# The routing of a mixture-of-experts block: the threshold search moved beside the first expert tiles, and the slot one-hots shared by VectorE and ScalarE

**Profile.** One profiled execution on the slowest core, in us unless ns is written; L12 is line 12 of the kernel. 1 busy time (PEld: TensorE's weight loads), 2 busy tenths in 40 slices (PEclk: granted clock), 3 DMA queues, 4 the chain that ended last, 5 costly groups with the idle time before them and its releaser, 6 DMA issues.

```text
span 3199.2 us, 38052 instructions
## 1 busy us (share of the span) xinstructions
PE 2576.5 (81%) x12731; PEld 1591.3 (50%) x12731; DVE 2519.0 (79%) x2798; ACT 1902.9 (59%) x3691; POOL 2264.1 (71%) x1412
## 2 busy tenths in 40 slices
PE   5688887888888888877888888888875464999998
PEld 3344444444444444444444444444432353888887
DVE  1499999999999999999999999999999644222222
ACT  0577677776777777776777777777764001433433
POOL 0377788887878787887888878888877692444443
PEclk8889898888999899998899999999986676999999
DMA  2334444554544444444555444444442101666663
GB/s 92 91 92 99 99 114 114 115 125 107 116 100 99 99 99 99 99 118 109 116 120 117 112 99 99 99 99 99 114 96 64 72 1 39 219 210 210 212 213 116
DMA packets 165465, 361.09 MB, mean 113 GB/s; under 512 B 18353, under 2 KB 89593, under 8 KB 157848
## 3 DMA queue, kind: packets, MB, share of 16 engines
q1 hardware_dynamic: 152504, 329.59, 41.0%
q0 software_dynamic: 12768, 29.08, 2.7%
HBM read 293.86 MB, written 69.30 MB: 114 GB/s over the span
## 4 chain that ended last, share of the span: by engine, by line
PE 38%; DVE 32%; issue 13%; ACT 11%; POOL 4%; DMA 1%; SPq 0%; DVEq 0%; POOLq 0%; ACTq 0%
DVE arena L1280 14%; DVE arena L1271 11%; PE banks L1191 7%; PE banks L1175 5%; PE banks L925 4%; PE banks L888 4%; POOL arena L612 3%; PE banks L1180 3%; PE banks L954 2%; PE banks L916 2%; PE banks L907 2%; ACT banks L662 2%; ACT arena L669 1%; DVE arena L1309 1%; DVE arena L1254 1%
## 5 line engine op out<-in xcount | busy, mean ns | idle before, releaser
L485 POOL TENSOR_TENSOR arena<-arena 128x1576 f32<-128x1576 f32 x384 | 1245.0, 3258 | 285.6 <-DVE arena L1280 285.6
L1280 DVE TENSOR_TENSOR_SCAN arena<-banks,arena 128x788 f32<-128x788 f32 x768 | 1359.6, 1789 | 58.1 <-ACT banks L662 19.9
L662 ACT ACTIVATE banks<-arena,neg_a 128x392 f32<-128x392 f32 x1536 | 842.2, 581 | 420.3 <-DVE arena L1280 411.2
L1271 DVE TENSOR_TENSOR arena<-arena,banks 128x1576 f32<-128x1576 f32 x384 | 681.0, 1773 | 30.3 <-DMA arena<-delta_du_scratch 19.6
L954 PE MATMUL banks<-arena,gather_q 128*32 128x394 f32 x3072 | 379.0, 569 | 0.3 <-POOL arena L485 0.3
L1521 DVE TENSOR_TENSOR arena<-banks,arena 128x384 f32<-128x384 f32 x57 | 31.8, 557 | 384.1 <-PE banks L1191 384.1
L630 POOL DMA_INDIRECT out_tokens<-arena x114 | 115.2, 1011 | 280.5 <-DVE arena L1527 263.1
L888 PE MATMUL banks<-wtok,arena 128*99 128x192 f32 x1536 | 264.5, 330 | 49.1 <-ACT arena L729 44.3
L907 PE MATMUL banks<-arena,v_lo 128*128 128x394 f32 x768 | 291.7, 523 | 2.8 <-DVE logits L1303 1.3
L888 PEld LDWEIGHTS banks<-wtok,arena 128*99 128x99 f32 x1536 | 249.2, 167 | 81.2 <-ACT arena L729 65.6
L669 ACT ACTIVATE arena<-arena 99x192 f32<-99x192 f32 x384 | 178.8, 536 | 125.8 <-POOL arena L479 121.7
(11 more groups left out here) (210 smaller groups left out, 4306.2 us busy)
## 6 DMA issues: line engine op xcount, KB each, us to landing
arena<-delta_du_scratch SPq DMA_DIRECT2D x384, 394.0 KB, 11.2
arena<-in_w_pack SPq DMA_DIRECT2D x57, 1155.0 KB
delta_du_scratch<-arena SPq DMA_DIRECT2D x96, 394.0 KB, 3.2
arena<-in_x SPq DMA_DIRECT2D x32, 1176.0 KB, 15.5
rows_scratch<-arena SPq DMA_DIRECT2D x32, 297.0 KB
rows_scratch<-arena SPq DMA_DIRECT2D x32, 294.0 KB
arena<-in_b SPq DMA_DIRECT2D x57, 96.0 KB
arena<-in_conv_w SPq DMA_DIRECT2D x1, 2304.0 KB, 9.2
```

The costliest lines, as they stand in the source:

```text
L485: pool.tensor_tensor(v[:, :, :], v[:, :, :], c_rep[r][:, u % NG].unsqueeze(1).to_broadcast([P, NQ, N2]), ALU.mult).then_inc(s_mulp, 1)
L662: ins = act.activation(o, d, ACT.Exp, scale=neg_a[:, c:c + 1])
L1271: dve.tensor_tensor(hb[u % BUFS][:, :, :], rep[m][:, :, 1, :], ps_b[:, 0:N2].unsqueeze(1).to_broadcast([P, NQ, N2]), ALU.mult).then_inc(s_ ...
L1280: dve.tensor_tensor_scan(v, decay[k % 2], v, 0.0, ALU.mult, ALU.add).then_inc(s_scan, 1)
```

**Old kernel.**

| what | value |
|---|---|
| measured time, median of 3 (lowest to highest) | 3194.55 us (3191.55 to 3195.04) |
| the profiled execution's own time; its span | 3200.91 us; 3199.2 us |
| busy share of the span: TensorE, VectorE, ScalarE, GpSimd | 81%, 79%, 59%, 71% |
| start of the slot one-hots (GpSimd, line 612) | 2526.05 us |
| slot numbers ready (VectorE, line 1469) | 2645.51 us |
| one search step on the chain, from line 1477 to the next one's | 2.87 us at first, 2.70 us later |
| a ScalarE pass 114 wide (line 839), alone | 278 ns |
| first transpose of tile 0; first product of the second matrix | 2693.95 us; 2710.60 us |
| period of one tile afterwards (line 1175 to line 1175) | 8.57 us |
| end of the last product; end of the span | 3186.31 us; 3199.2 us |

**Task.**

```python
probs = jax.nn.softmax(xf @ switch_w + switch_b, axis=-1)
prob_max = jnp.max(probs, axis=-1)
routes = jnp.argmax(probs, axis=-1)
sort_idx = jnp.lexsort((-prob_max, routes))     # within an expert, by falling probability
...
keep = rank < capacity
h = jax.nn.gelu(jnp.einsum('ecd,edf->ecf', buf[:E], w1) + b1[:, None, :], approximate=False)
o = jnp.einsum('ecf,efd->ecd', h, w2) + b2[:, None, :]
y = jnp.where(keep[:, None], o[routes, dest_c], xf)
out = y * prob_max[:, None]                     # and the residual is added
```

**Patch.**

- The high one-hots leave GpSimd. For the first four columns of each group VectorE makes both halves (eight small instructions, as many as before); for the other four ScalarE makes them as relu(v - v·|i - d|), with one Abs and two Relu for each column.
- The first 15 counts of the search, the count of ties, and the gate transposes leave their place ahead of the tiles: TensorE takes two of them before tile 0 and one each in the midst of a tile's first product, after it, and after its second product, until all are done. The counts and the matrix `same` are bf16.
- VectorE adds the bias to a tile's raw output into a ring of 12 (`raw`), four tiles of them between search steps; the gates are applied later (`finish`), up to two tiles after each raw tile. The rows gathered are a ring of 12 too, six of them cleared before and six after the first gathers.
- The last two hidden parts of a tile share one bank, with the 64-row products in another order and one more wait in front of the last. The other bank now serves the search.

```diff
+            for t in range(GROUPS):                       # ScalarE
+                need(act, s_slotmm, t - 1)
+                for j in range(BY_DVE, GROUP):            # BY_DVE = 4, GROUP = 8
+                    ins = act.activation(hot_abs[t % 2][:, j - BY_DVE, :], iota[:, 0:SC], ACT.Abs, bias=dhin[:, c:c + 1])
+                ins.then_inc(s_hotabs, 1)
+                act.wait_ge(s_hotabs, t + 1)
+                for j in range(BY_DVE, GROUP):
+                    act.activation(hi_hot[t % 2][:, j, 0, :], v, ACT.Relu, scale=idw[:, c:c + 1], bias=idp[:, c:c + 1])
+                    ins = act.activation(hi_hot[t % 2][:, j, 1, :], v, ACT.Relu, scale=probn[:, c:c + 1], bias=prob[:, c:c + 1])
+                ins.then_inc(s_hotid, 1)
...
-            for t in range(GROUPS):                       # GpSimd
-                for j in range(GROUP):
-                    ins = pool.tensor_scalar(hi_hot[t % 2][:, j, 0, :], iota[:, 0:SC], dhi[:, c:c + 1], idw[:, c:c + 1], ALU.is_equal,
-                                             ALU.mult)
...
-                for j in range(GROUP):                    # VectorE, one_hots(t)
+                for j in range(BY_DVE):
+                    dve.tensor_scalar(hi_hot[t % 2][:, j, 0, :], iota[:, 0:SC], dhi[:, k:k + 1], idp[:, k:k + 1], ALU.is_equal,
+                                      ALU.mult)
                     ins = dve.tensor_scalar(hi_hot[t % 2][:, j, 1, :], iota[:, 0:SC], dhi[:, k:k + 1], prob[:, k:k + 1],
                                             ALU.is_equal, ALU.mult)
...
                 for f in range(KF):                       # TensorE, hidden(k)
-                    pe.matmul(hidden_part(k, f), wp[g][:, f * P:(f + 1) * P], x[:, 0, :], start=(f not in (2, 3)),
+                    pe.matmul(hidden_part(k, f), wp[g][:, f * P:(f + 1) * P], x[:, 0, :], start=(f not in (2, 3, 5)),
                               stop=False, skip_group_check=True)
-                for f in range(KF):
+                count()
+                for f in (4, 1, 0, 3, 2, 5):
+                    if f == 5:
+                        pe.wait_ge(s_m1a, k + 1)
                     mm = pe.matmul(hidden_part(k, f), wp[g][v, c:c + P], x[v, 1, :], start=False, stop=True,
                                    skip_group_check=True)
+                    if f == 4:
+                        mm.then_inc(s_m1a, 1)
...
-            pe.wait_ge(s_gate, 1)
+            count()
+            count()
             tile_t(0)
             hidden(0)
+            count()
             tile_t(1)
             for k in range(TILES):
                 if k + 1 < TILES:
                     hidden(k + 1)
+                    count()
                 if k + 2 < TILES:
                     tile_t(k + 2)
                 expert_out(k)
+                count()
...
+            def between(t):                               # VectorE, in the search
+                if t >= 6 and t % 3 == 0:
+                    raw(done[0])
+                    done[0] += 1
...
-            for k in range(TILES):
-                kept_input(k)
-                finish(k)
+            ready = 0
+            for k in range(done[0], TILES):
+                raw(k)
+                for _ in range(2):
+                    if ready < k:
+                        finish(ready)
+                        ready += 1
+            for k in range(ready, TILES):
+                finish(k)
```

More of the change, by code:

```diff
@@ L54 @@
 GRING = 4
-RING = 6
-ORING = 4
+RING = 12
+CLEARED = 6
 SC = SLOTS // P
@@ L62 @@
 GROUPS = COLS // GROUP
+BY_DVE = GROUP // 2
 EPS = 1e-5
@@ L74 @@
 R_CONSTS = 7
-S_CONSTS = R_CONSTS + 10 + RING
+S_CONSTS = R_CONSTS + 11 + CLEARED
 FIRST, LAST = slice(0, COLS - 4), slice(COLS - 4, COLS)
@@ L181, in build @@
         grow = [carve(P, 2, 2 * DIM) for _ in range(RING)]
-        assert at[0] <= ob_at, (at[0], ob_at)
+        mo = [carve(P, 2, DIM) for _ in range(RING)]
+        mo_end = at[0]
         at[0] = ob_at
+        assert CLEARED * 4 * DIM <= at[0]
         lo_hot = [carve(H0, GROUP, P) for _ in range(2)]
@@ L187, in build @@
         assert at[0] <= spv_at, (at[0], spv_at)
-        at[0] = ob_at
-        mo = [carve(P, 2, DIM) for _ in range(ORING)]
-        mt = [carve(P, 2, DIM) for _ in range(ORING)]
         at[0] = spv_at
@@ L197, in build @@
         place = carve(H0, E, COLS)
-        exv, prob, rsum, vmax, absent, rank_t, destf, dlo, dhi, idw, iota, one_cols = (carve(H0, COLS) for _ in range(12))
+        assert at[0] >= mo_end, (at[0], mo_end)
+        exv, prob, rsum, vmax, absent, rank_t, destf, dlo, dhi, idw, iota, one_cols, dhin, probn, idp = (carve(H0, COLS) for _ in range(15))
+        hot_abs = [carve(H0, GROUP - BY_DVE, SC) for _ in range(2)]
         desti, dlo_i, dhi_i = (carve(H0, COLS).bitcast(I32) for _ in range(3))
@@ L216, in build @@
         prob_t = carve(SC, P)
-        same = carve(SC, SC)
-        earlier = carve(SC, SC)
+        same = carve(SC, SC // 2).bitcast(BF16)
+        earlier = carve(SC, SC // 2).bitcast(BF16)
         ways = carve(SC, WAYS)
@@ L221, in build @@
         over = carve(SC, WAYS, P)
-        cnt = carve(SC, WAYS)
+        cnt = carve(SC, WAYS // 2).bitcast(BF16)
         best = carve(SC, WAYS)
@@ L248, in build @@
         ps_s = pb[5]
-        ps_x = pb[6]
         ps_t = pb[7]
         ps_hid = (pb[0:2], pb[2:4])
-        ps_last = pb[4:6]
+        ps_last = pb[4]
         ps_out = pb[6]
@@ L331, in build @@
         s_hotid = sem("ids_by_one_hot_ready")
+        s_hotabs = sem("one_hot_distances_ready")
         s_slotmm = sem("slot_products_done")
@@ L342, in build @@
         s_w = [sem(f"expert_weights_landed{i}") for i in range(GRING)]
+        s_clear = sem("row_buffers_cleared")
         s_gat = [sem(f"rows_gathered{i}") for i in range(RING)]
@@ L345, in build @@
         s_mtc = sem("tile_transposes_copied")
+        s_m1a = sem("hidden_part_4_done")
         s_m1 = sem("hidden_product_done")
@@ L351, in build @@
         s_mo = sem("tile_rows_ready")
-        s_put = [sem(f"tile_rows_stored{i}") for i in range(ORING)]
+        s_put = [sem(f"tile_rows_stored{i}") for i in range(RING)]
         CLEAR = 5
@@ L372, in hidden_part @@
                 return ps_hid[r][f % 2][:, f // 2 * TS:(f // 2 + 1) * TS]
-            return ps_last[f - 4][:, r * TS:(r + 1) * TS]
+            return ps_last[:, (f - 4) * TS:(f - 3) * TS]
         block = ctx.enter_context(nc.Block())
@@ L455, in _ @@
                 sp.wait_ge(s_stored[r], 16 * PAIRS)
-            for r in range(ORING):
-                sp.wait_ge(s_put[r], 32 * ((TILES + ORING - 1 - r) // ORING))
+            for r in range(RING):
+                sp.wait_ge(s_put[r], 32 * ((TILES + RING - 1 - r) // RING))
         @block.gpsimd
@@ L529, in slot_consts @@
                           allow_small_or_imprecise_dtypes=True).then_inc(s_pool1, 1)
+                pool.iota(idp.rearrange("p (b f) -> p b f", f=2), [[-L, IMAGES], [-HSTEP, 2]], base=NOBODY, channel_multiplier=-1,
+                          allow_small_or_imprecise_dtypes=True).then_inc(s_pool1, 1)
                 pool.iota(iota, [[1, P]], base=0, channel_multiplier=0, allow_small_or_imprecise_dtypes=True).then_inc(s_pool1, 1)
@@ L535, in slot_consts @@
                 pool.iota(column_p, [[0, 1]], base=0, channel_multiplier=1, allow_small_or_imprecise_dtypes=True).then_inc(s_pool1, 1)
-                for r in range(RING):
+                for r in range(CLEARED):
                     pool.memset(grow[r], 0.0).then_inc(s_pool1, 1)
@@ L602, in _ @@
             last_token = pool.to_reg(TOK - 1)
-            for t in range(GROUPS):
[L606 to L609, removed]
-                for j in range(GROUP):
-                    c = t * GROUP + j
-                    ins = pool.tensor_scalar(hi_hot[t % 2][:, j, 0, :], iota[:, 0:SC], dhi[:, c:c + 1], idw[:, c:c + 1], ALU.is_equal,
-                                             ALU.mult)
-                ins.then_inc(s_hotid, 1)
             def gather(k):
@@ L625, in put @@
             def put(k):
-                r = k % ORING
+                r = k % RING
                 pool.wait_ge(s_mo, k + 1)
@@ L635, in _ @@
             pool.wait_ge(s_stored[1], 16 * PAIRS)
-            for k in range(RING):
+            for k in range(CLEARED):
+                gather(k)
+            for k in range(CLEARED, RING):
+                pool.memset(grow[k], 0.0).then_inc(s_clear, 1)
+            pool.wait_ge(s_clear, RING - CLEARED)
+            for k in range(CLEARED, RING):
                 gather(k)
@@ L834, in _ @@
             router_exp(LAST, 2)
+            for t in range(GROUPS):
+                if t == 0:
+                    act.wait_ge(s_pool1, S_CONSTS)
+                    act.wait_ge(s_dest, 1)
+                need(act, s_slotmm, t - 1)
+                for j in range(BY_DVE, GROUP):
+                    c = t * GROUP + j
+                    ins = act.activation(hot_abs[t % 2][:, j - BY_DVE, :], iota[:, 0:SC], ACT.Abs, bias=dhin[:, c:c + 1])
```

(87 more changed lines are left out.)

**After the run.** New time over old: 0.9781, so faster.

The changed kernel takes 3124.01 us (3123.04 to 3125.05, four runs); the kernel before took 3194.53 us beside it (3191.55 to 3195.04). The ratio is 0.9781, with a 95% interval of 0.9766 to 0.9795: 70.5 us less. The two profiled spans differ by 75.9 us, 3199.2 to 3123.3: the profiled execution of the kernel before (3200.91 us) was 6.4 us above its median, that of the changed kernel (3125.05 us) 1.0 us.

A forecast was written before the change was run, and what follows sets the result against it. Behind the untouched main loop, one-hots (limited by GpSimd), search and 57 tiles (later ones bound by TensorE) ran one after the other. The terms 53 + 39 - 9 - 2 gave 81 us less, 3114 us, range 3092 to 3150.

The forecast's parts named there:

- GpSimd was the limit of the one-hots: Slot one-hots before the change: GpSimd busy 112.62 of 120.05 us, at 890 ns a column, hardly any idle time.
- All three engines would land near 3.5 us a group of eight columns, 53 us less: Slot one-hots: VectorE about 3.4 us, ScalarE up to 3.3, TensorE 3.4 a group; stage 67 us, 53 less.
- The allowance for a slow start of that stretch: Slot one-hots: slow first groups, before TensorE holds the higher clock, were included in the 67 us for the stage.
- TensorE would hold the higher clock: Slot one-hots: TensorE, no longer starved, holds the higher clock after the first groups; estimated 3.4 us a group at full clock.
- The 5.72 us that the forecast gave to a group at half clock: Slot one-hots, in the slower case: TensorE stays at half clock, 16 times 5.72 us plus 10, taking back some 34 us.
- The search would leave about 8 us ahead of tile 0: Ahead of tile 0: prob's transpose and two 2.8 us steps remain of 47.40 us, so 39 us leave the chain.
- The handshakes would give back 9 us in the first five tiles: First five tiles: 15 later handshakes, 2.7 us steps not fitting behind 1.50 us of products; 1.8 us a tile, 9 in all.
- The later tiles would keep their pace: Tiles after the first five: each keeps its 8.57 us, bound by TensorE.
- The rival in which the new order and wait make the 64-row products run in single file: All 57 tiles: 1.09 us more each, 62 us; with half-clock one-hots 3210 us; chance of slower 0.03.
- The end would grow by 2 us: End of the kernel: about 2 us more, the last but one tile being finished and stored behind the last raw one.
- Its four terms: Whole kernel: one-hots 53 us less, search 39 less, first five tiles 9 back, end 2 back; 81 us less.

**Why the prediction was right.**

The forecast was 3114 us, with a range of 3092 to 3150; the time is 3124.01, 70.5 us less than before. The cause is two stretches ahead of the tiles. Making the slot one-hots took 73.61 us in place of 119.95, since GpSimd no longer set their pace; and the first tile began 5.96 us behind them in place of 48.44, since the search had moved beside the first tiles, which took 6.2 us more for it. Each part was undone alone. With the search put back ahead of the tiles, and all else as changed, the time from the slot numbers through the first five tiles was 33.3 us longer (some 2.4 us of it in one VectorE pass that stood beside GpSimd's clearing of buffers), and the kernel took 3156.65 us; with the one-hots put back on GpSimd their stretch was 43.3 us longer, and the kernel took 3167.72 us. What stayed gained in these two runs is 3.0 us in the one-hots, whose cause is open, and 3.8 us in the search, whose steps with bf16 counts were shorter also without the overlap. The end of the span gave back 7.2 us.

- **GpSimd was the limit of the one-hots: right.** Its 128 passes of about 890 ns filled 112.62 us of the old stretch of 119.95. Without them the stretch is 73.61 us, and with them again 116.94 us.
- **All three engines would land near 3.5 us a group of eight columns, 53 us less: the mis-sized term.** The gain was 46.3 us. The step that failed is ScalarE's price: its passes were taken at 278 ns at most, from one pass of 114 x 128 that reads a bank and has scale and bias as constants. Here an Abs pass with its bias from a tile took 376 ns, a Relu pass with scale and bias from tiles 467 to 471 ns, and the Relu passes followed each other by 374 ns. A group so took 4.25 us, all on ScalarE, and TensorE waited 13.6 us between groups for it. With a constant for the scale, and the same numbers computed, the Relu passes followed each other by 280 ns, a group took 3.51 or 3.60 us, the stretch 63.45 us and the kernel 3111.5 us. So the 3.5 us held nearly for the work, and not for the operands that the change gave to ScalarE.
- The Trainium skill, "ScalarE: Activation LUTs", section "What ACT_TABLE_LOAD costs", has this price: each operand read from a tile adds some 93 ns, and passes in a row overlap by about as much. The trace agrees: a Relu pass took 374 to 379 ns with one such operand and 467 to 471 ns with two, and with two the next one began 374 ns later.
- **The allowance for a slow start of that stretch: too large, which was luck.** The forecast of 67 us is 16 groups of 3.5 us, which leaves 11 us for the start. The measured 73.61 us are 16 groups of 4.25 us and 5.6 us more. The price missed by 12 us, and the start hid 5.4 us of it.
- **TensorE would hold the higher clock: right.** Its granted clock was 0.73 in the old stretch, where it was busy for 74.39 of 119.95 us and waited for GpSimd between groups, and 0.94 in the new one: 0.59 in the first group, 1.00 (2.4 GHz) from the third on, with 3.32 us a group, near the estimate of 3.4. The 5.72 us that the forecast gave to a group at half clock are too short: that group ran at a mean clock of 0.58, and one at 0.50 (1.2 GHz) throughout took 6.43 us. At that length TensorE, and not ScalarE, would have been the limit of the new stretch. With GpSimd back in the one-hots the clock was 0.74.
- **The search would leave about 8 us ahead of tile 0: right, and a little too much.** It was 5.96 us, in place of 48.44. A step ahead of the tiles is 2.37 us, where the forecast used 2.8: a count, now bf16, takes 0.23 to 0.26 us on the chain, 0.56 before.
- **The handshakes would give back 9 us in the first five tiles: right in kind, 6.2 us in size.** The place was named: behind the 1.50 us of 64-row products a step does not fit. VectorE's five passes from one count to the next end 2.1 us after the first, and such a tile takes 9.70 us in place of 8.57.
- **The later tiles would keep their pace: right.** Fifty-one tiles took 437.34 us, and 437.26 before. The rival in which the new order and wait make the 64-row products run in single file did not happen: they take 1.50 us in the trace after, as before.
- **The end would grow by 2 us: too small; it was 7.2.** Applying the gates right behind each raw tile took 2.6 us of it away, so the lag of one tile was sized about right. Most of the rest is in the closing: GpSimd's last instruction, a drain of its queue, ends 7.6 us after the last store is issued, where it was 3.7 us before. It stayed at 7.6 us with two stores in its queue in place of four, and with four store semaphores in place of twelve. Its cause is open; the longer rings, and the gathers' semaphores, doubled from six to twelve, were not tried alone.

By these terms, 46.3 + 42.5 - 6.2 - 7.2 + 0.5 for the earlier start is 75.9 us, the difference of the two profiled spans. Of the measured medians it is 70.5 us, since the profiled execution of the kernel before was 6.4 us above its median and that of the changed kernel 1.0 us above its own. The loop ahead of the one-hots, the same in all of these kernels, varies by as much: they began between 2517.2 and 2525.6 us in the seven profiles. The forecast was 81 us less. Its four terms were off by -6.7, +3.5, +2.8 and -5.2 us, so that it came so near is in part that misses cancelled.

**What to carry to other kernels.**

When work is moved to a free engine, price it by a row of the same operand kinds, not only of the same width: here a scale read from a tile cost 93 ns a pass and made ScalarE the new limit, 10 us of the stretch. A chain of small steps between two engines can be hidden in another stage's queue almost whole, 33 of 39 us here. Compare each gap that the host stage offers with one step: the gap that is shorter (1.50 us of products against 2.1 us of VectorE's passes from one count to the next) tells what comes back. Look behind the last useful instruction too: the closing of the program grew by 3.9 us, which only the closing instructions' own rows show.

**What the runs showed of the hardware.**

- ScalarE's time for one pass of 99 x 114 depends on where scale and bias come from: 374 to 379 ns with one of them in a tile, 467 to 471 ns with both.
- GpSimd needed 887 to 890 ns for a compare-and-multiply of 99 x 114 with two operands from tiles. VectorE's eight such passes of a group start 0.25 us apart in the changed kernel, each 335 ns long.
- GpSimd's closing drain after indirect stores ended 3.7 us after the last issue in the kernel before, and 7.6 us after it in the changed kernel and its five variants, whether two or four stores were queued at the end and whether four or twelve semaphores counted them. What makes it longer is open.
